# A four-layer graph network: another order of TensorE's products, earlier row statistics and narrower powers in the first pipeline

## The diff under test

Three things in the first pipeline. On TensorE, the second transposes of a group come ahead of the last of the four quarters of the small products by `Wf2` (32 in all, 8 in a quarter); the second product by `Wf1` goes behind the product by `Wg2`, and the third and fourth behind the first transposes. On VectorE, the first statistics of the next group are made behind `s2b` of this step, ahead of VectorE's wait for `powa`, and no longer at the start of the step. On GpSimd and in what VectorE makes of it, `powc` takes 12 columns where the step has statistics of gathered rows, else 8 while there are node groups, else 4.

```diff
@@ class Step
         self.side = lambda lag: UNIT_AT.get(s - lag)
+        self.width = 12 if s + 1 in UNIT_AT else 8 if s < NG else 4
@@ gpsimd, step
-                    inverse_root(rn[:, s % 2, 0, 0:12], vv[:, 0:12]).then_inc(powc, 1)
+                    inverse_root(rn[:, s % 2, 0, 0:q.width], vv[:, 0:q.width]).then_inc(powc, 1)
@@ tensor, step
+                def mm4(c):
+                    pe.wait_ge(gelu_made, 4 * ba + c + 1)
+                    for r in range(R):
+                        mm = pe.matmul(pm4[:, r * D:(r + 1) * D], gT[:, c, r * P:(r + 1) * P], Wf2[:, c, :],
+                                       start=(c == 0 and r == 0), stop=(c == 3), skip_group_check=True)
+                    return mm
+
...
                 if ba is not None:
                     mm3(0)
-                    mm3(1)
                 if mi is not None:
                     pe.wait_ge(r_made, mi + 1)
                     ge(pe, x1_made, mi)
                     rows_times(pm2, w["r"], Wg2[:]).then_inc(mm2_done, 1)
                 if ba is not None:
-                    mm3(2)
-                    mm3(3)
+                    mm3(1)
                 if q.turn is not None:
                     pe.wait_ge(xh1_made, q.turn + 1)
                     ge(pe, h_made, q.turn)
                     transposes(pT1, lambda r: w["xh1"][:, r, :]).then_inc(t1_done, 1)
                 if ba is not None:
+                    mm3(2)
+                    mm3(3)
                     ge(pe, u_made, ba)
-                    for c in range(4):
-
-                        pe.wait_ge(gelu_made, 4 * ba + c + 1)
-                        for r in range(R):
-                            mm = pe.matmul(pm4[:, r * D:(r + 1) * D], gT[:, c, r * P:(r + 1) * P], Wf2[:, c, :],
-                                           start=(c == 0 and r == 0), stop=(c == 3), skip_group_check=True)
-                    mm.then_inc(mm4_done, 1)
+                    for c in range(3):
+                        mm4(c)
                 if mi is not None:
                     pe.wait_ge(xh2_made, mi + 1)
                     ge(pe, n2_made, mi)
                     transposes(pT2, lambda r: w["xh2"][:, r, :]).then_inc(t2_done, 1)
+                if ba is not None:
+                    mm4(3).then_inc(mm4_done, 1)
@@ vector, step
+            def first_stats(m):
+                dve.wait_ge(x_loaded[m % 3], 16 * (m // 3 + 1))
+                rows_stats(st[:, m % 2, LN1, :], lambda r: xin3[m % 3][:, r, :], st1_made)
+
             def step(q):
                 s, mi, ba, a = q.s, q.mid, q.ffn, q.new
                 b = s % 2
-                if a is not None:
-                    dve.wait_ge(x_loaded[a % 3], 16 * (a // 3 + 1))
-                    rows_stats(st[:, b, LN1, :], lambda r: xin3[a % 3][:, r, :], st1_made)
+                if a == 0:
+                    first_stats(0)
...
                     V.tensor_tensor(s2b[:, mi % 2], xc_ring[mi % 2], w["x1"][:], ALU.add).then_inc(s_made, 1)
+                if s + 1 < NG:
+                    first_stats(s + 1)
...
                     dve.wait_ge(powc, s + 1)
-                    V.scalar_tensor_tensor(out=rn[:, b, 1, 0:12], in0=ch_s[:, 0:12], scalar=-0.5, in1=rn[:, b, 0, 0:12],
+                    V.scalar_tensor_tensor(out=rn[:, b, 1, 0:q.width], in0=ch_s[:, 0:q.width], scalar=-0.5, in1=rn[:, b, 0, 0:q.width],
                                            op0=ALU.mult, op1=ALU.mult).then_inc(nm_made, 1)
```

## The computation

```python
# L0
xn = layernorm(x, g1, b1)
msg = relu(xn[src] + edge_attr)
aggr = segment_sum(msg, dst, num_segments=N)
h = (1.0 + eps_gin) * xn + aggr
h = relu(h @ Wg1 + bg1) @ Wg2 + bg2
x = x + h
xn2 = layernorm(x, g2, b2)
f = gelu(xn2 @ Wf1 + bf1, approximate=False) @ Wf2 + bf2
return x + f
# around it: x = _layernorm(x + L0(x)); then
# L1: (1 + eps) * X + segment_sum(X[col], row); x = _layernorm(x + L1(x)), and so on for L2, L3
```

## Where the time went without the edit

| | |
|---|---|
| median of 3 runs | 2821.12 us (2819.08 to 2822.73) |
| profiled execution | 2819.83 us, span 2818.1 us |
| PE busy | 2272.1 us, 81% |
| DVE busy | 2183.1 us, 77% |
| POOL busy | 2130.1 us, 76% |
| ACT busy | 1784.6 us, 63% |
| stretch 110 to 330 us: PE / DVE / ACT / POOL busy of 220 us | 212.40 / 165.00 / 177.62 / 200.64 us |
| stretch 620 to 1050 us: the same of 430 us | 414.49 / 318.99 / 331.62 / 390.85 us |
| stretch 1180 to 1240 us: the same of 60 us | 53.08 / 48.76 / 27.85 / 48.63 us |

### One profiled run, no edit

The page is one execution under the profiler, slowest core; times in us unless marked ns, Lnnn a source line. Parts: engine busy times, 40 slices in busy tenths (PEclk is TensorE's granted clock), DMA queues, the critical chain, the costliest instruction groups (busy, mean ns, idle before and its releaser), DMA issues. The chain is left out here.

```text
span 2818.1 us, 46819 instructions
## 1 busy us (share of the span) xinstructions
PE 2272.1 (81%) x12335; PEld 1603.5 (57%) x12335; DVE 2183.1 (77%) x8365; ACT 1784.6 (63%) x3624; POOL 2130.1 (76%) x1720
## 2 busy tenths in 40 slices
PE   2999999999999999998862466655888888588884
PEld 1767677676666666766651454523666666344442
DVE  3777777777777777888853699867999999588886
ACT  2788887877777777544431577733888888433331
POOL 5899999989999998577882678778757773457775
PEclk9999999999999999999975688878999999788776
DMA  3433332221212121133238666535455555201110
GB/s 72 92 102 116 106 98 84 79 68 58 67 57 67 58 67 45 34 40 44 39 40 249 194 202 197 168 93 150 165 175 193 194 193 167 71 23 34 35 37 24
DMA packets 289692, 281.66 MB, mean 100 GB/s; under 512 B 52606, under 2 KB 201454, under 8 KB 289449
## 3 DMA queue, kind: packets, MB, share of 16 engines
q1 hardware_dynamic: 246249, 234.17, 26.7%
q0 software_dynamic: 43200, 44.70, 7.9%
HBM read 137.89 MB, written 142.34 MB: 99 GB/s over the span
## 5 line engine op out<-in xcount | busy, mean ns | idle before, releaser
L619 POOL TENSOR_TENSOR rn<-chv,mhalf 128x8 f32<-128x8 f32 (+3 forms) x429 | 755.8, 1770 | 286.6 <-DVE chv L1650 133.1
L872 PE MATMUL pm<-Wf,gT 128*128 128x128 f32 x3936 | 459.5, 275 | 0.0
L872 PEld LDWEIGHTS pm<-Wf,gT 128*128 128x128 f32 x3936 | 451.3, 192 | 12.9 <-issue 12.9
L840 PE MATMUL pm3a<-w_n,Wf 128*128 128x512 f32 x492 | 265.1, 621 | 20.6 <-ACT gT L1046 20.4
L840 PE MATMUL pm3b<-w_n,Wf 128*128 128x512 f32 x492 | 251.4, 592 | 0.0
L1125 ACT ACTIVATE w_n<-pT,cols 128x512 f32<-128x512 f32 x123 | 95.6, 777 | 245.7 <-PE pT L805 245.7
L805 PE MATMUL pT<-ident,w_xh 128*128 128x128 f32 x1032 | 167.8, 286 | 99.8 <-DVE w_xh L1388 46.7
L805 PEld LDWEIGHTS pT<-ident,w_xh 128*128 128x128 f32 x1032 | 119.8, 144 | 182.1 <-DVE w_xh L1388 73.9
L1046 ACT ACTIVATE gT<-pm3a,bf1c 128x512 f32<-128x512 f32 x246 | 167.2, 680 | 52.3 <-PE pm3a L840 52.3
L1050 ACT ACTIVATE oB<-ub,ynm 128x128 f32<-128x128 f32 x392 | 181.2, 489 | 0.0
L1382 DVE SCALAR_TENSOR_TENSOR rn<-chs,rn 128x4 f32<-128x4 f32 x127 | 22.3, 176 | 201.1 <-POOL rn L619 201.1
(11 more groups left out here) (326 smaller groups left out, 6355.4 us busy)
## 6 DMA issues: line engine op xcount, KB each, us to landing
table_y<-oB SPq DMA_DIRECT2D x97, 256.0 KB, 2.0
xin<-in_x_dram SPq DMA_DIRECT2D x66, 256.0 KB, 2.6
table_c<-oA SPq DMA_DIRECT2D x65, 256.0 KB, 2.0
out_dram<-s2b SPq DMA_DIRECT2D x65, 256.0 KB, 2.0
table_y<-X SPq DMA_DIRECT2D x51, 256.0 KB, 3.8
gT<-table_y SPq DMA_DIRECT2D x38, 256.0 KB, 4.4
xin<-table_b SPq DMA_DIRECT2D x34, 256.0 KB, 2.8
table_b<-s2b SPq DMA_DIRECT2D x33, 256.0 KB
```

The lines of the kernel that those rows point to most:

```text
L619: return POOL.tensor_tensor(out, in_, mhalf[:, 0:in_.shape[-1]], ALU.pow)
L840: pe.matmul(pm3[c % 2][:], Wf1[:, c * P:(c + 1) * P], f(w["n2"][:]), start=True, stop=True).then_inc(mm3_done, 1)
L872: mm = pe.matmul(pm4[:, r * D:(r + 1) * D], gT[:, c, r * P:(r + 1) * P], Wf2[:, c, :], start=(c == 0 and r == 0), stop=(c == 3), skip_grou ...
```

## Measured

About level: a run takes 0.24% less time than it did.

The changed kernel takes 2815.12 us (2811.18 to 2818.24, 13 runs) against 2821.83 us of the kernel before, timed beside it. The ratio is 0.9976, with a 95% interval of 0.9968 to 0.9985: faster by 0.24%, 6.7 us. The forecast was 2798 us.

The account below looks back on a forecast made before the run. GpSimd was taken to bound the node steps of the first pipeline. From 2821 us, 28 of 30 us saved by narrower powers came off and 5.5 us for edge steps were added: 2798 us, range 2787 to 2813.

Parts of the forecast that it names:

- GpSimd bounds the node steps: Node steps of the first pipeline: GpSimd sets their length; only 29 of 119 steps found it waiting for VectorE's variances.
- 30 us from four columns in every second node step, 28 of them gained: GpSimd's powers: four columns cost 0.61 us, dropped in 49 of about 98 node steps, 30 us; 28 us taken as gained.
- In the old order TensorE could shorten a step by hardly 0.1 us: TensorE, node steps: small products end at 336.18, second transposes start at 336.26; moving the last quarter, 0.93 us, permits shortening.
- The edge steps with sums lose 0.25 us each: Some 22 edge steps: VectorE's sum starts 1.5 us after the second transposes instead of 1.25, costing 5.5 us in all.
- the shorter power is hidden behind this wait: Edge steps with sums: the narrower power gains nothing, hidden behind VectorE's wait for the last quarter of small products.
- The earlier statistics fit in the wait for the power: VectorE: the first statistics move from the stretch before the second variances into a wait for the power; no separate size.
- The strongest way to the other side: Later gelus: ScalarE and TensorE hold node steps, none of 30 us gained, edge steps lose up to 0.4 each; 2830 us.

## Afterwards

### Why the prediction was right in part and wrong on the saving

The prediction was 2798 us with a range of 2787 to 2813; 2815.12 us were measured, 6.7 less than before where 23 were forecast.

**The main cause.** The narrower powers alone, without the other two parts, took 2779.33 us, 42 us less than before. TensorE's new order takes most of it back: narrower powers with the new order took 2809.99 us, and the whole change 2815.12. Of that, 22 us lie in the steps with the sums of L1 (from step 104 on), where the last quarter of the small products now comes behind the second transposes and VectorE waits 1.30 us for it: with the old order put back in these steps alone a step took 12.25 us instead of 13.36, and the kernel 2786.72 us.

**GpSimd bounds the node steps: right.** In the changed kernel it waits for variances in only 31 of 120 steps. In the late node steps (58 to 96) GpSimd is busy 19.86 us a pair before, 19.99 in the changed kernel and 19.85 with narrower powers alone, and the pair takes 21.71, 21.84 and 21.69 us: the length follows GpSimd's own work within 0.02 us.

**30 us from four columns in every second node step, 28 of them gained: the step that failed.** The price of the columns was right: the power fell from 2.271 to 1.639 us in the late steps, 0.63 where 0.61 was forecast. But the node steps 6 to 97 gave 11.5 us where the sum had 26, because it took GpSimd's other instructions as fixed. The late ones (57 to 97) should have given 11.4 us and cost 2.6. There the narrower power lets the next indirect gather start 0.53 us into VectorE's scan of 1.28 us over the running maximum, and it is held: 1.58 us instead of 1.03; other gathers meet VectorE's sum `s2b` and take up to 1.44 us. Per pair 0.78 us of growth stand against 0.63 saved. With the scan replaced by statistics that keep VectorE busy about as long but read one tensor from SBUF (the running maximum is left out), the gather took 1.03 us, the 40 late steps fell from 436.7 to 419.9 us and the kernel to 2795.66; the same replacement in the kernel before, where the gather begins 0.12 us ahead of the scan's end, left these steps at 433.7 against 434.1 us.

The early ones (6 to 57) gave 14.1 us where the sum had 14.6, and that is in part luck. In steps 6 to 50 the powers fell by only 0.43 us a pair, and the gathers by 0.15, since fewer of them start inside `s2b` (21 instead of 43). With narrower powers alone none did, and the same steps gave 18 us instead of 11.8.

The Trainium skill's page "SBUF — State Buffer", section "Who interferes with whom", states that a VectorE instruction with two inputs in SBUF contends with a GpSimd instruction that reads SBUF; its section "Summary: rules for kernel authors" adds that the one that comes second is blocked until the first is over. The trace agrees for the gathers, whose indices lie in SBUF: 0.55 us more behind a scan with two inputs, nothing behind statistics with one.

**In the old order TensorE could shorten a step by hardly 0.1 us: wrong.** It was read off the listed end of the 32 small products, 3.74 us after their start. With narrower powers alone, in the old order, the transposes followed 3.58 us after their start and early node steps shrank from 11.02 to 10.61 us. The busy share of TensorE was no proof of a bound either: in the kernel before it's listed as busy 212.40 of 220 us there, 10.64 of the 11.02 us of a step, and yet the step shrank to 10.61 us with the same products. So the new order had nothing to enable, and the forecast credited it with the gain.

**The edge steps with sums lose 0.25 us each: right.** They lost 0.31 (13.05 to 13.36 us), since VectorE's sum of small products and residual starts 1.59 us behind the transposes where 1.5 was forecast. The forecast said that the shorter power is hidden behind this wait, and that was right too, but it put no price on it: with the old order in these steps it was worth 13.05 - 12.25 = 0.80 us a step. In the kernel before VectorE waited 0.93 us for the power of 12 columns just there. The wait hid three times what the term counted.

**The earlier statistics fit in the wait for the power: right, and they gain nothing.** With narrower powers, adding them moved no stretch of the first pipeline by more than 0.7 us. In the steps 6 to 50 the order and the statistics together cost 6 us, the order without them 2. Both kernels have some 7 us of gathers held by `s2b` there, which narrower powers alone have not; with the order alone shorter powers make up for part of it (6.08 us a pair against 6.25). Why the powers differ was not isolated.

**The strongest way to the other side: not what happened.** It had ScalarE and TensorE hold every node step at its old length, 2830 us; the early steps shrank from 11.02 to 10.76, and in the late ones, which did not shrink, it was the gathers.

Behind the first pipeline all these kernels have the same instructions, and yet their profiles differ there by up to 8 us (1366.1 to 1374.4 us). That stays unexplained, so that a term of this size in a whole time should not be read as an effect in the steps.

### What to carry to other kernels

When a saving lets an instruction of GpSimd start earlier, look at what VectorE runs at the new time: an operation with two inputs in SBUF that began first holds an indirect gather until it ends, and the saving can be gone. Ask of each part of a change what it gains without the others; here one of three parts held the whole gain, and another took back three quarters of it. When a wait that the change makes hides a saving, put a price on the saving as if the wait weren't there: it tells what the wait costs.

### What the runs showed of the hardware

The hold on the gather grows with the rest of VectorE's instruction. Indirect gathers of X beside `s2b`, a sum of 128x512 fp32 with both inputs in SBUF, by start, the rest of `s2b` still to come at that time, and the gather's duration; all from the timelines of the kernel before and the changed one:

```
gather at            rest of s2b    gather
831.18 (changed)        0.12 us     0.95 us
845.81 (before)         0.18 us     1.00 us
856.54 (before)         0.36 us     1.17 us
841.79 (changed)        0.62 us     1.44 us
```

From the second line on the gather takes 0.95 us plus the rest less 0.13, within 0.02. Behind the scan, with 0.75 us to come, the same sum gives 1.57 us, and 1.58 were measured. A gather that begins ahead of `s2b` isn't held, though they overlap; with narrower powers alone:

```profile
321.53 0.96 POOL L623 DMA_INDIRECT gr<-in_x_dram,src_i  x1 [0.30 <-issue]
...
322.08 0.68 DVE L1378 TENSOR_TENSOR s2b<-w_xc,w_x 128x512 f32<-128x512 f32 x1
```

The listed length of a long run of matmuls (3.74 us for 32) is more than its pace (3.58 us to the next instruction that doesn't wait): slack of some tenths can't be read from such ends.
